# Paged attention with a residual: values gathered in rows of four keys, and some differences moved from VectorE to GpSimd

### What is the reference?

```python
q = rmsnorm_rope(x @ Wq.T); k = rmsnorm_rope(x @ Wk.T); v = x @ Wv.T
k_all = concat([k_cache[block_table], k]); v_all = concat([v_cache[block_table], v])
scores = where(valid, q @ k_all.T * SCALE, -1e30)     # 512 cached + 32 own keys
x = x + (softmax(scores) @ v_all) @ Wo.T
h = gelu(einsum('bct,bch->bht', x * cmask, W_sess[session]) + b_sess[session])
x = x + (einsum('bht,hs->bst', h, W2) + b2) * tmask
```

### What does the change do?

The value cache is seen as rows of four neighbouring keys: one indirect DMA per sequence fetches 128 rows of 4 KB instead of four that fetch 128 rows of 1 KB each. A key now sits at another place, so the transposes of the weights take every fourth column of `PB`. GpSimd takes the difference of each `x` tile (`xl`), of the key chunks (`kl`, now in unit 5 instead of 4), and of every second piece of the projection weights (`wl`, after the first pair) and of the output weights (`wol`). In the second layer the products use half of the rows, or half of the columns, where the other half of the operand was zero. The index arithmetic and the semaphore counts follow.

```diff
-C_ALL = C_PAIR + NP
+C_ALL = C_PAIR + NP + 1
+SUB = PSIZE // BLK
...
+        PB4 = PB[:, :, 0:L].rearrange("p i (n k) -> p i k n", k=BLK)
...
-        IDX = sb("IDX", [P, NT * BT * BLK], I32)
-        IDXC = sb("IDXC", [P, 2, BT * BLK], U32)
+        IDX = sb("IDX", [P, B], I32)
+        IDXC = sb("IDXC", [P, 2, BT], U32)
...
+        def wait_wl(e, p, k):
+            if isinstance(p, int) and p == 0:
+                e.wait_ge(v_wl, k + 1)
+            elif k % 2:
+                e.wait_ge(g_wl, p * 3 + (k // 2 - 2))
+            else:
+                e.wait_ge(v_wl, p * 3 + (k // 2 + 4))
...
         def _(pool):
-            def load_v(T, par, b, blocks):
-                if blocks[0] == 0:
-                    pool.wait_ge(v_idx, T + 1)
-                    pool.wait_ge(t_pv, done(T, 2 * b + 1))
...
-                for blk in blocks:
-                    n = b * BLK + blk
-                    nc.gpsimd.indirect_dma_start(
-                        out=VV[:, b, blk, :], out_offset=None, in_=vc,
-                        in_offset=bass.IndirectOffsetOnAxis(ap=IDXC[:, par, n:n + 1], axis=0)).then_inc(d_v[b], 16)
+            def load_v(T, par, b):
+                pool.wait_ge(v_idx, T + 1)
+                pool.wait_ge(t_pv, done(T, 2 * b + 1))
...
+                nc.gpsimd.indirect_dma_start(
+                    out=VV[:, b, :, :].rearrange("p k c -> p (k c)"), out_offset=None, in_=vc,
+                    in_offset=bass.IndirectOffsetOnAxis(ap=IDXC[:, par, b:b + 1], axis=0)).then_inc(d_v[b], 16)
...
+            def minus(dst, a, hi):
+                return nc.gpsimd.tensor_tensor(dst, a, hi.bitcast(F32), ALU.subtract)
+
+            def xl(T):
+                pool.wait_ge(a_xh, T + 1)
+                minus(XL[:, :, :], XR[:, :, :], XH[:, :, :]).then_inc(g_xl, 1)
+
+            def kl(c):
+                pool.wait_ge(a_kh, c + 1)
+                minus(KOUT[:, :, :, 1, :], by_page(KIN[:, :]), KOUT[:, :, :, 0, :]).then_inc(g_kl, 1)
+
+            def wl(p, k):
+                pool.wait_ge(a_wh, pieces(p, k))
+                minus(piece(WL, k), AREAS[AREA[k]], piece(WH, k)).then_inc(g_wl, 1)
+
+            def wol(p, h):
+                pool.wait_ge(a_woh, p * QH + (h + 1))
+                minus(WOL[:, h, :], STAGE[:, h % 2, :], WOH[:, h, :]).then_inc(g_wol, 1)
...
-                    half = range((u % 2) * 2, (u % 2) * 2 + 2)
-                    if u < 4:
-                        load_v(T, par, 2 + u // 2, half)
-                    elif ahead or nxt:
-                        load_v(T + 1, 1 - par, u // 2 - 2, half)
+                    if u in (0, 2):
+                        load_v(T, par, 2 + u // 2)
+                    elif u in (4, 6) and (ahead or nxt):
+                        load_v(T + 1, 1 - par, u // 2 - 2)
...
+                    if u == 5 and par == 0 and c is not None:
+                        kl(c)
+                    if known(t) == 1:
+                        for h in HEADS[u][1:2]:
+                            wol(p, h)
+                    if ahead == 0 and nxt:
+                        for k in PIECES_OF[u]:
+                            if k % 2:
+                                wl(p + 1, k)
+                    if u == 7 and (ahead >= 2 or nxt):
+                        xl(T + 2)
...
         def _(dve):
...
-                    if u == 4 and par == 0 and c is not None:
-                        kl(c)
...
-                        for h in HEADS[u]:
+                        for h in HEADS[u][0:1]:
                             wol(p, h)
                     if ahead == 0 and nxt:
                         for k in PIECES_OF[u]:
-                            wl(p + 1, k)
+                            if k % 2 == 0:
+                                wl(p + 1, k)
...
-                        if u == 7 and (ahead >= 2 or nxt):
-                            xl(T + 2)
...
         def _(pe):
...
-                    turn(pPT[:, k * P:(k + 1) * P], PB[:, u % 2, k * P:(k + 1) * P], IDENT[:, :])
+                    turn(pPT[:, k * P:(k + 1) * P], PB4[:, u % 2, k, :], IDENT[:, :])
...
-                    pe.wait_ge(d_v[b], (T + 1) * (16 * BLK))
+                    pe.wait_ge(d_v[b], (T + 1) * 16)
...
-                    mm(pH[par][half], WB[:, par, half, :], XM[:, par, :], start=True, stop=True).then_inc(f_h, 1)
+                    rows = slice(half * HID1, (half + 1) * HID1)
+                    mm(pH[par][half], WB[rows, par, half, :], XM[rows, par, :], start=True, stop=True).then_inc(f_h, 1)
...
-                    last = mm(pY[par][:, :], W2B[:, half, :], HB[par][:, half, :], start=(half == 0), stop=(half == 1))
+                    cols = slice(half * 2 * N_SRC, (half + 1) * 2 * N_SRC)
+                    last = mm(pY[par][cols, :], W2B[:, half, cols], HB[par][:, half, :], start=True, stop=True)
...
-        "vc": c(v_cache.reshape(NP * PAGES * PSIZE, VC)),
+        "vc": c(v_cache.reshape(NP * PAGES * SUB, BLK * VC)),
```

More of the change, by code:

```diff
@@ L95, in cond_resid_kernel @@
         RAMP = sb("RAMP", [P, L])
-        IDX = sb("IDX", [P, NT * BT * BLK], I32)
-        IDXC = sb("IDXC", [P, 2, BT * BLK], U32)
+        IDX = sb("IDX", [P, B], I32)
+        IDXC = sb("IDXC", [P, 2, BT], U32)
         LENB = sb("LENB", [P, B])
-        PAIR = sb("PAIR", [P, NP])
+        PAIR = sb("PAIR", [P, NP + 1])
         BIAS, RSUM, RS = sb("BIAS", [P, UN]), sb("RSUM", [P, UN]), sb("RS", [P, UN])
@@ L135, in cond_resid_kernel @@
         L1_SESS, L1_PAR = 1 + BT, 1 + 4 * BT
-        D_IDX, D_SMALL, D_CST = BT + 1, BT + 2, 4
+        D_IDX, D_SMALL, D_CST = 2, BT + 2, 4
         def bank(name, shape):
@@ L168, in cond_resid_kernel @@
             sem("a_" + n) for n in ("kh", "pt", "exp", "oth", "qkv", "qth", "xh", "wh", "woh", "sin"))
[L169 to L173, removed]
+        v_pn, v_max, v_norm, v_otl, v_rs, v_ss, v_var, v_qn, v_v = (
+            sem("v_" + n) for n in ("pn", "max", "norm", "otl", "rs", "ss", "var", "qn", "v"))
+        v_qtl, v_wl, v_wol, v_op, v_mask, v_idx, v_angle, v_tabs, v_own = (
+            sem("v_" + n) for n in ("qtl", "wl", "wol", "op", "mask", "idx", "angle", "tabs", "own"))
+        g_rstd, g_u, g_rope, g_new, g_kl, g_xl, g_wl, g_wol = (
+            sem("g_" + n) for n in ("rstd", "u", "rope", "new", "kl", "xl", "wl", "wol"))
         v_step, g_step, s_step, a_step = (sem(n) for n in ("v_step", "g_step", "s_step", "a_step"))
@@ L317, in _ @@
             sp.dma_start(FREQ, cst[:, C_FREQ:C_FREQ + HALF]).then_inc(d_small, 16)
-            for b in range(BT):
-                sp.dma_start(IDX[b * S:(b + 1) * S, :], table[b, :].partition_broadcast(S)).then_inc(d_idx, 16)
-            sp.dma_start(PAIR[:, :], cst[:, C_PAIR:C_PAIR + NP]).then_inc(d_idx, 16)
+            sp.dma_start(IDX[:, :], table).then_inc(d_idx, 16)
+            sp.dma_start(PAIR[:, :], cst[:, C_PAIR:C_PAIR + NP + 1], allow_slow_non_contiguous=True).then_inc(d_idx, 16)
             sp.dma_start(PAGE[:, :], pages).then_inc(d_page, 16)
@@ L363, in _ @@
             for k in (4, 5):
-                sp.wait_ge(v_wl, pieces(0, k - 4))
+                wait_wl(sp, 0, k - 4)
                 load_w(sp, 0, k)
-            sp.wait_ge(v_xl, 1)
+            sp.wait_ge(g_xl, 1)
             load_x(sp, 1)
@@ L373, in _ @@
                 store_k(sp, k, kout(k))
-            sp.wait_ge(v_wl, pieces(0, 4))
+            wait_wl(sp, 0, 4)
             load_wo(0, 0)
@@ L410, in more_wo @@
                 def more_wo(n):
-                    sp.wait_ge(v_wol, p * QH + 2 * n)
+                    sp.wait_ge(v_wol, p * REP + n)
+                    sp.wait_ge(g_wol, p * REP + n)
                     load_wo(p, n)
@@ L427, in tile @@
                     if ahead >= 2 or nxt:
-                        sp.wait_ge(v_xl, T + 2)
+                        sp.wait_ge(g_xl, T + 2)
                         load_x(sp, t + 2 if ahead >= 2 else 1 - ahead)
                 if ahead == 0 and nxt:
-                    sp.wait_ge(v_wl, pieces(p + 1, 0))
+                    wait_wl(sp, p + 1, 0)
                     load_w(sp, p + 1, 4)
@@ L439, in tile @@
                 if ahead == 0 and nxt:
-                    sp.wait_ge(v_wl, pieces(p + 1, 1))
+                    wait_wl(sp, p + 1, 1)
                     load_w(sp, p + 1, 5)
@@ L447, in tile @@
                 if c is not None and par == 0:
[L450 to L453, removed]
+                    sp.wait_ge(g_kl, c)
                     sp.dma_start(KIN[:, :], kT[bass.ds(c, 1)].rearrange("a d n -> d (a n)")).then_inc(d_kin[AHEAD - 1], 16)
                 if c is not None and par == 1:
-                    sp.wait_ge(v_kl, c - (AHEAD - 1))
+                    sp.wait_ge(g_kl, c + 1)
                     store_k(sp, c, KOUT[:, :, :, :, :])
@@ L479, in tile @@
                     if ahead == 0:
-                        sp.wait_ge(v_wl, pieces(p + 1, 4))
+                        wait_wl(sp, p + 1, 4)
                         load_wo(p + 1, 0)
@@ L523, in _ @@
         def _(pool):
```

(63 more changed lines are left out.)

### What does the profiler show before the change?

The page is one execution under the profiler, slowest core; times in us unless marked ns, Lnnn a source line. Parts: engine busy times, 40 slices in busy tenths (PEclk is TensorE's granted clock), DMA queues, the critical chain, the costliest instruction groups (busy, mean ns, idle before and its releaser), DMA issues.

```text
span 2530.6 us, 64869 instructions
## 1 busy us (share of the span) xinstructions
PE 2345.4 (93%) x15361; PEld 2079.3 (82%) x15361; DVE 1905.3 (75%) x5856; ACT 1129.7 (45%) x2707; POOL 1849.0 (73%) x2078
## 2 busy tenths in 40 slices
PE   2699999999889999999888999999988999999988
PEld 1588888888778888888777888888878888898873
DVE  7677787778676787777776787777767778877766
ACT  3344444444444444444444444444444444444435
POOL 6567787778576787788675887778757788877860
PEclk7799999999899999999998999999989999999999
DMA  8877777777777777777866777777777677777753
GB/s 254 268 225 212 217 214 228 215 218 224 219 202 205 208 210 224 218 216 222 256 182 198 205 212 230 216 216 212 223 229 216 195 211 209 207 210 210 206 151 117
DMA packets 735215, 538.27 MB, mean 213 GB/s; under 512 B 90800, under 2 KB 650304, under 8 KB 734912
## 3 DMA queue, kind: packets, MB, share of 16 engines
q1 hardware_dynamic: 537600, 330.21, 44.3%
q0 software_dynamic: 49696, 134.83, 18.8%
q10 hardware_dynamic: 147680, 70.84, 9.9%
HBM read 492.53 MB, written 47.19 MB: 213 GB/s over the span
## 4 chain that ended last, share of the span: by engine, by line
PE 45%; DVE 26%; issue 12%; ACTq 6%; SPq 4%; ACT 3%; POOL 2%; DMA 1%; DVEq 1%; POOLq 0%
PE pF L1117 17%; PE pO L1207 10%; PE pS L1117 8%; DVE PB L844 6%; ACTq L290 5%; PE pPT L1188 4%; DVE MASK L831 4%; DVE QU L878 4%; SPq L290 3%; PE pO L1208 2%; DVE QU L888 2%; DVE PN L870 1%; DVE PB L859 1%; DVE OTL L827 1%; PE pQ L1160 1%
## 5 line engine op out<-in xcount | busy, mean ns | idle before, releaser
L538 POOL DMA_INDIRECT VV<-in_vc,IDXC x1024 | 1038.0, 1014 | 361.7 <-issue 309.3
L657 ACT ACTIVATE PB<-PB,BIAS 128x544 f32<-128x544 f32 x512 | 384.2, 750 | 792.9 <-DVE BIAS L844 791.5
L1207 PEld LDWEIGHTS pO<-PTS,VV 128*128 128x128 f32 x4096 | 529.5, 194 | 136.5 <-DVE OTL L827 108.9
L1207 PE MATMUL pO<-PTS,VV 128*128 128x128 f32 x4096 | 561.1, 281 | 74.6 <-DVE OTL L827 73.9
L844 DVE CUSTOM_DVE_ANT_0 PB<-pS,MASK 128x544 f32<-128x544 f32 x512 | 368.6, 720 | 275.7 <-PE pS L1117 270.8
L1117 PE MATMUL pS<-KK,QTH 128*128 128x288 f32 (+1 forms) x2048 | 464.5, 316 | 13.1 <-issue 5.8
L1117 PE MATMUL pF<-WH,XH 128*128 128x512 f32 x768 | 316.5, 412 | 43.8 <-DVE WL L827 19.2
L1117 PEld LDWEIGHTS pS<-KK,QTH 128*128 128x128 f32 x2048 | 328.5, 194 | 14.8 <-issue 14.5
L1188 PE MATMUL pPT<-IDENT,PB 128*128 128x128 f32 x2048 | 314.4, 277 | 14.8 <-DVE PB L859 11.7
L859 DVE TENSOR_SCALAR PB<-PB,RS 128x544 f32<-128x544 f32 x512 | 302.1, 590 | 18.0
L1117 PE MATMUL pF<-WH,XL 128*128 128x512 f32 x768 | 314.7, 410 | 0.0
(11 more groups left out here) (104 smaller groups left out, 3962.0 us busy)
## 6 DMA issues: line engine op xcount, KB each, us to landing
KK<-kd SPq DMA_DIRECT2D x3088, 64.0 KB
KK<-kd ACTq DMA_DIRECT2D x1008, 64.0 KB
VV<-in_vc,IDXC POOLq DMA_INDIRECT x1024
ACC<-accd SPq DMA_DIRECT2D x64, 256.0 KB
accd<-ACC SPq DMA_DIRECT2D x64, 256.0 KB
XR<-in_xT SPq DMA_DIRECT2D x63, 256.0 KB
TAB<-tabd SPq DMA_DIRECT2D x63, 256.0 KB, 3.2
kd<-KOUT SPq DMA_DIRECT2D x26, 512.0 KB
```

Source lines behind the costliest of these rows:

```text
L538: nc.gpsimd.indirect_dma_start(out=VV[:, b, blk, :], out_offset=None, in_=vc, in_offset=bass.IndirectOffsetOnAxis(ap=IDXC[:, par, n:n + 1] ...
L657: nc.scalar.activation(PB[:, u % 2, :], PB[:, u % 2, :], ACT.Exp, bias=BIAS[:, u:u + 1], scale=-1.0, accum_out=RSUM[:, u:u + 1]).then_inc( ...
L1207: mm(pO[:, 0:P], VV[:, b, k, hk * D:(hk + 1) * D], PTS[:, u % 2, k, :], start=(k == 0), stop=False)
```

### How fast was the old version?

| | |
|---|---|
| time, median of 3 (us) | 2530.44 (2529.62 to 2531.02) |
| the profiled execution, its own time (us) | 2532.45 |
| span of the profile (us) | 2530.6 |
| TensorE: products / weight loads busy (us) | 2345.4 (93%) / 2079.3 (82%) |
| VectorE busy (us) | 1905.3 (75%) |
| GpSimd busy (us) | 1849.0 (73%) |
| ScalarE busy (us) | 1129.7 (45%) |
| DMA | 538.27 MB, 213 GB/s |

### What happened to the run time?

The kernel now needs 1.4% less time.

The changed kernel takes 2495.82 us (2488.88 to 2498.14) beside 2530.73 us for the kernel before, a ratio of 0.9855 with a 95% interval from 0.9834 to 0.9877: about 35 us faster. The profiled execution has a span of 2493.9 us, 36.7 us less than before.

The account below looks back on a forecast made before the run. TensorE was taken to set the pace in the attention tiles, about 5% idle, with VectorE's late OTL opening the gaps. Gains of 35 us (KOUT), 18 (XL, weight pieces) and 7 (last stretch) sum to 60: 2470 us, range 2438 to 2512.

Parts of the forecast that it names:

- fewer gathers were counted only as room: GpSimd: 1024 gathers become 256, freeing about 780 us; the 130 or so differences taken over cost it about 200 us.
- The key chunks: VectorE's wait at KOUT for ScalarE, 45.9 us in 25 waits: moving the step to GpSimd gains about 35 us.
- XL and the weight pieces: Differences moved from VectorE to GpSimd: about 18 us gained, since VectorE is behind only in part of each tile.
- The second layer: Last 91 us, TensorE busy for 79.92: products by half rows and half columns may overlap a little, 7 us.
- The strided transposes: Transposes read PB at every fourth number: if 142 ns loads double and half shows, 145 us cost, about 2615 us; held unlikely.

### Why was the prediction right in its direction and too large in its size?

The prediction was 60 us of gain, from 2530 to 2470 us, in a range from 2438 to 2512. The time fell by 35 us, to 2495.8 us.

**The main cause.** GpSimd issues 256 gathers instead of 1024. With that alone the kernel before took 2510.7 instead of 2533.3 us. And it is the condition for the second part of the gain: the difference of the key chunks, moved to GpSimd alone, changed nothing (2533.6 beside 2533.3 us), but added to the fewer gathers it brought the time to 2487.3 beside 2532.1 us, another 22 us. What the busy GpSimd costs VectorE is hardly waiting (10.4 us in all for steps of GpSimd before, 7.0 with the fewer gathers), but longer operations: with the fewer gathers alone VectorE is busy for 1834.2 instead of 1905.3 us with the same instructions.

The parts found by runs add up: 22.6 us for the gathers, 22 for the key chunks on top of them, 10 for the second layer, less 19 for the weights' differences, about 36 us beside the 35 measured. That the time came to lie in the range is in part luck: the forecast had neither the 22.6 us nor the loss of 19, and these two nearly cancel.

**The step that failed: fewer gathers were counted only as room.** The prediction said that the 780 us which the gathers free let GpSimd take other work, and gave them no gain of their own. The room was there: GpSimd took over 114 differences (130 were forecast), and its busy time still fell from 1849.0 to 1223.5 us. But the fewer gathers have a gain of their own, 22.6 us. Two things show it with the fewer gathers alone: TensorE's weight loads wait 85.6 us for `OTL` instead of 108.9, and VectorE's own operations are shorter, because they meet GpSimd's less: the `x` difference 703 instead of 1170 ns, the division 534 instead of 590 ns. With the key chunks alone on GpSimd and all 1024 gathers, such a meeting stretched the division from 0.50 to 2.04 us in each of the 24 tiles with a chunk, 37 us together, which undid the gain of the wait that was saved. The Trainium skill, in "GPSIMD Engine Reference", section "Key points", says that GpSimd shares its SBUF interfaces with VectorE and contends with VectorE instructions that read two SBUF inputs or run in a 2-port mode. The traces agree for the first kind: the `x` difference, which reads two SBUF tiles, took 1.19 us on the mean in the 48 cases before in which it met GpSimd's rotation and a conversion, and 0.69 us in the 48 cases with the fewer gathers in which it met nothing or only a gather. The division reads one tile; no run here shows in which mode it ran.

**The key chunks: the mechanism was right, the term was too large.** 35 us were forecast for the wait of VectorE for ScalarE. The usual tile with a chunk did fall from 36.4 to 34.86 us. But added to the fewer gathers the move gave 22 us, and taken out of the changed kernel it cost 15 (2513.2 beside 2533.3 us, so 20 us of gain instead of 35). Part was given back: ScalarE now waits 33.8 us for the load of the chunk, where it waited 1.1 us. The tiles became shorter, but SyncE, which issues the load behind many page loads, fell behind: in five tiles with a chunk one after another it issued the load 4.4, 1.8, 0.8, 0.5 and 0.1 us before ScalarE was free for it, where in the same tiles of the kernel before it was 6.8 to 8.2 us ahead. One tile took 42.5 us for such a wait with only the fewer gathers and the key chunks changed.

**XL and the weight pieces: forecast as a gain of 18 us, but the weights are a loss.** With all the weights' differences back on VectorE the changed kernel took 2478.3 us beside 2532.1, 19 us better than with about half of them on GpSimd. In the trace of the changed kernel TensorE waits 30.7 us in all for low parts of the output weights from GpSimd, once for 7.31 us. What went ahead of that wait (GpSimd, then VectorE), and the product that waited (start us, duration us):

```profile
1932.86 1.69 POOL L579 TENSOR_TENSOR QU<-QU,TAB 128x512 f32<-128x512 f32 x1 [3.60 <-DVE QU L925]
1934.62 0.73 POOL L584 TENSOR_TENSOR QU<-QU 128x256 f32<-128x256 f32 x1
1935.31 0.97 POOL L585 TENSOR_TENSOR QU<-QU 128x256 f32<-128x256 f32 x1
1936.24 1.45 POOL L589 TENSOR_TENSOR WOL<-STAGE,WOH 128x512 fp32r<-128x512 f32 x1
```

```profile
1931.40 0.69 DVE L868 TENSOR_TENSOR WOL<-STAGE,WOH 128x512 fp32r<-128x512 f32 x1 [2.27 <-ACT WOH L681]
1932.01 0.68 DVE L925 TENSOR_TENSOR QU<-QU,RSTD 128x512 f32<-128x512 f32 x1
```

```profile
1937.84 0.76 PE L1145 MATMUL pF<-WOH,OTH 128*128 128x512 f32 x1 [7.31 <-POOL WOL L589]
```

ScalarE had the high parts of both pieces ready by 1931.89, and VectorE made its low part at 1931.40. GpSimd made the other only at 1936.24, because in its list the rotation stands in front of it, and the rotation waits for a normalisation of VectorE that stands behind VectorE's own piece. As for `XL`, no run undid it alone, but no gain of it can be seen: fewer gathers and key chunks (44.8 us) and the new second layer (10.0 us) make 54.8 us, and the changed kernel with the weights back, which has `XL` on GpSimd besides, gained 53.8 us, within the spread of its executions (2474.4 to 2486.1 us). With the fewer gathers alone `XL` had already fallen from 1170 to 703 ns on VectorE.

**The second layer: forecast 7 us, measured 10.0.** From the last addition to the end it is 66.2 us before and 56.2 after, and 55.3 to 56.3 us in every kernel that has the half products, 66.2 to 67.6 in those that have not. The stretch from the last addition on, before and after, in the columns us, busy us of TensorE's products, its weight loads, VectorE, ScalarE and GpSimd, then the granted clock and the DMA's share and GB/s:

```profile
2465.00:2531.00 66.00, 57.05 (x128) 23.50 (x128) 41.94 (x115) 33.94 (x49) 0.00 (x0) 0.99 0.36 116
```

```profile
2438.00:2494.00 56.00, 36.59 (x128) 8.82 (x128) 42.05 (x115) 31.08 (x51) 0.00 (x0) 0.95 0.43 137
```

Two products in the changed kernel, each in its own half of the rows:

```profile
2461.38 0.69 PE L1317 MATMUL pPT<-VV,QU 64*128 64x512 f32 x1 [1.11 <-DVE VV L1103]
2461.39 0.69 PE L1317 MATMUL pO<-VV,QU 64*128 64x512 f32 x1
```

They start 10 ns apart and run side by side. The Trainium skill, in "TensorE: Matmul & The Clock Gate", section "Part 3: Packing small matmuls — row/col tiling", says that products in different row groups of the array run at the same time; this trace agrees. TensorE's busy time in the stretch fell by 20.5 us, from 57.05 to 36.59, but the time only by 10, for VectorE and ScalarE have the same work as before (42.05 and 31.08 us busy) and TensorE now waits for them (its products 14.2 us for VectorE's `VV` alone).

**The strided transposes: the danger that was named is small, but not nil.** The prediction feared a doubling of the 142 ns and 145 us. The load takes 209 ns, and most of the 67 ns more is hidden. What shows is the step of a tile in which nothing else waits: 34.86 us, and 34.43 us when the transposes read neighbouring columns, 0.43 us for 32 transposes. Over 64 tiles that would be 27 us, but the run without the stride came to 2491.9 us (a gain of 41.4 us over its kernel before instead of 34.9), since late chunk loads took most of it back (ScalarE waited 52.8 us for them, where it waited 33.8).

A reading of the prediction was off without harm: TensorE idle for 31.9 of 600 us is 135 us over the whole run, not some 100; the sum does not use it.

What stays open in part: why the tiles around a change of weights gained 14.3 us from the fewer gathers alone. In these twelve tiles the idle time before TensorE's products fell by 11.8 us, 7.5 of them before products that wait for `OTL` and 4.5 before those that wait for GpSimd's rotation. What makes `OTL` late there was not followed further.

### What carries over to other kernels?

An engine that is off the critical path but busy for most of the time (here GpSimd, 73%) is not free of cost: its operations can lengthen those of another engine that they meet (here VectorE's). Before work is moved to it, take work from it, and look where in its list the new step will stand: behind a step that waits for the very engine that was to be relieved, it comes later than before. When tiles become shorter, look at what issues the loads (here SyncE): its work per tile stays the same, and its lead shrinks.

### What did the runs show of the hardware?

An indirect DMA costs GpSimd about the same for 128 rows of 4 KB (1066 ns) as for 128 rows of 1 KB (1014 ns). TensorE's loads of 128 columns of float32 that lie 16 bytes apart take 209 ns instead of 142, of which about 13 ns (0.43 us by 32) show in a tile that TensorE bounds. GpSimd takes the difference of two 128x512 tiles in 1.3 to 1.4 us; VectorE took one of `x` in 0.69 us when it met no operation of GpSimd or only a gather, and in 1.19 us when it met GpSimd's rotation. A division of 128x544 numbers by VectorE took 0.50 us in all of 293 cases that met no operation of GpSimd, and 2.04 us on the mean in the 24 cases that met the chunk's difference behind `RSTD`.
